# A wavelet tokeniser at the head of a four-layer kernel: gate products moved to TensorE, transfers merged, statistics deferred

### What is the reference?

```python
for _ in range(3):
    cur, h, v, d = _dwt2(cur)
    details.append((h, v, d))
aw = sigmoid(cur.reshape(B, -1) @ Wa + ba)
rec = cur * aw[:, :, None]
for (h, v, d), (Wd, bd) in zip(reversed(details), det_params):
    flat = stack([h, v, d], axis=1).reshape(B, -1)
    w = softmax(flat @ Wd + bd, axis=-1)
    rec = _idwt2(rec, h * w[:, 0], v * w[:, 1], d * w[:, 2])
h = concatenate([rec, txt], axis=1)
h = h + L0_attn(layernorm(h))      # the attention normalises once more
```

### What was edited?

The gate weights come in one transfer, with the contraction on the partitions. Every 128 columns of the detail values are transposed by TensorE, copied to SBUF by ScalarE and multiplied with a slice of the weights that holds all 16 partition positions; VectorE picks each partition's own position out of the result. In the two larger levels of the rebuilding ScalarE scales two bands and GpSimd adds and subtracts them. The image goes out in three transfers; batch 0 comes back by two, the other seven together by three. Only batch 0's statistics stay in the tokeniser; those of batch 1 stand in the start of the attention, those of batches 2 to 7 in its first batch. The scale of two normalisations in a row is one power: (var (1 + eps) + eps^2)^-0.5.

The core of the diff; the inputs' new layout is left out:

```diff
+    G1, G2, G3 = 3 * n1 // 128, 3 * n2 // 128, 4 * n3 // 128
+    NG = (G1 + G2 + G3) // 4
+    NTURN = 6
...
+        det1 = sb("det1", [128, 3, n1])
+        det2 = sb("det2", [128, 3, n2])
+        low3 = sb("low_band", [128, 4, n3])
+        a3 = low3[:, 0, :].rearrange("p (r c) -> p r c", r=2)
+        det = [det1[:, :, :], det2[:, :, :], low3[:, 1:4, :]]
...
+        def det_of(g):
+            c = 4 * g
+            return 1 + c // 8 if c < G1 else 4 if c + 4 <= G1 + G2 else 5
+        def chunk(c):
+            if c < G1:
+                return det1[:, :, :].rearrange("p j n -> p (j n)")[:, 128 * c:128 * c + 128]
+            if c < G1 + G2:
+                c -= G1
+                return det2[:, :, :].rearrange("p j n -> p (j n)")[:, 128 * c:128 * c + 128]
+            c -= G1 + G2
+            return low3[:, :, :].rearrange("p j n -> p (j n)")[:, 128 * c:128 * c + 128]
+        def weights(c):
+            if c < G1:
+                return 112, 48, wd[:, 48 * c:48 * c + 48], c == 0, c == G1 - 1
+            if c < G1 + G2:
+                return 64, 48, wd[:, 48 * c:48 * c + 48], c == G1, c == G1 + G2 - 1
+            at = 48 * (G1 + G2) + 64 * (c - G1 - G2)
+            return 0, 64, wd[:, at:at + 64], c == G1 + G2, c == G1 + G2 + G3 - 1
...
             rows = ins["x"].rearrange("(p r) c -> p r c", r=RB)
+            for i in range(4):
+                sync.dma_start(img[:, 4 * i:4 * i + 4, :], rows[:, 4 * i:4 * i + 4, :]).then_inc(img_in[i], 16)
+            h0_rows = h0.rearrange("(p r) c -> p r c", r=RB)
+            sync.wait_ge(image_ready, 1)
+            sync.dma_start(h0_rows[:, 0:8, :], out[:, 0:8, :]).then_inc(h0_half, 16)
+            sync.wait_ge(image_ready, 2)
+            sync.dma_start(h0_rows[0:16, 8:16, :], out[0:16, 8:16, :]).then_inc(h0_first, 16)
+            sync.dma_start(h0_rows[16:128, 8:16, :], out[16:128, 8:16, :]).then_inc(h0_rest, 16)
+            sync.wait_ge(h0_half, 16)
+            sync.wait_ge(h0_first, 16)
+            sync.dma_start(sh.h[:, 0:2, :], h0[0:2 * TT, :].rearrange("(t p) c -> p t c", p=TT)).then_inc(h_first, 16)
+            sync.wait_ge(h0_rest, 16)
+            later = h0[IMG:B * IMG, :].rearrange("(b q) c -> q b c", q=IMG)
+            for t in range(2):
+                sync.dma_start(sh.h[:, NT + t:NTILES:NT, :], later[t * TT:(t + 1) * TT]).then_inc(sh.h_rest, 16)
             sync.wait_ge(sh.weights_in, 48)
...
+            for n in range(3):
+                cols, r0, r1 = ((64, 0, 4), (128, 0, 4), (128, 4, 8))[n]
+                lv = 1 if n == 0 else 0
+                part = slice(r0 * cols, r1 * cols)
+                hi = (hi2 if lv else hi1)[:, 2 * r0:2 * r1, :]
+                a, b = (e[lv][:, part].rearrange("p (r c) -> p r c", c=cols) for e in (e1, e2))
+                pool.wait_ge(e_ready, n + 1)
+                g.tensor_tensor(hi[:, 0:8:2, :], a, b, ALU.add)
+                g.tensor_tensor(hi[:, 1:8:2, :], a, b, ALU.subtract).then_inc(hi_ready, 1)
+            pool.wait_ge(h_done, 1)
+            g.tensor_tensor(sh.rs[:, 0:NT], sh.rs[:, 0:NT], sh.mhalf[0:TT, 0:NT], ALU.pow)
...
+            act.dma_start(gb[:, :], ins["gb"].partition_broadcast(128)).then_inc(gb_in, 16)
+            act.dma_start(wd[:, :], ins["wd"]).then_inc(wd_in, 16)
             act.dma_start(sh.cols[:, :, :], ins["cols"]).then_inc(sh.weights_in, 16)
+            for i in range(4):
+                act.wait_ge(img_in[i], 16)
             act.dma_start(sh.h[IMG - 2 * TT:TT, 2:NTILES:NT, :], ins["txt"].rearrange("b q c -> q b c")).then_inc(txt_in, 16)
             act.dma_start(sh.w[:, 0:3, :, :], ins["w"][:, 0:3, :, :]).then_inc(sh.weights_in, 16)
             act.dma_start(sh.rows[:, :, :], ins["rows"].partition_broadcast(TT)).then_inc(sh.weights_in, 16)
+            act.dma_start(sh.w[:, 3:, :, :], ins["w"][:, 3:NW, :, :]).then_inc(sh.late_weights_in, 16)
+            act.dma_start(sh.w_last[:, :, :, :], ins["w"][:, NW:, :, :]).then_inc(sh.late_weights_in, 16)
+            for g in range(NG):
+                act.wait_ge(turn_done, g + 1)
+                nc.scalar.activation(turned[:, g, :], psG[g % NTURN][:, :], ACT.Copy).then_inc(turn_out, 1)
             act.wait_ge(z_ready, 1)
             nc.scalar.activation(ez[:, 0:1], z[:, 0:1], ACT.Exp, scale=-1.0)
             nc.scalar.activation(ez[:, 1:10], z[:, 1:10], ACT.Exp).then_inc(exp_done, 1)
+            act.wait_ge(ez_ready, 1)
+            for lv, part in ((1, slice(0, n2)), (0, slice(0, n1 // 2)), (0, slice(n1 // 2, n1))):
+                w = 4 if lv else 7
+                nc.scalar.activation(e1[lv][:, part], det[lv][:, 1, part], ACT.Copy, scale=ez[:, w + 1:w + 2])
+                nc.scalar.activation(e2[lv][:, part], det[lv][:, 2, part], ACT.Copy,
+                                     scale=ez[:, w + 2:w + 3]).then_inc(e_ready, 1)
+            act.wait_ge(h0_half, 16)
+            act.wait_ge(h0_first, 16)
+            act.dma_start(sh.h[0:IMG - 2 * TT, 2, :], h0[2 * TT:IMG, :]).then_inc(h_first, 16)
+            act.wait_ge(h0_rest, 16)
+            act.dma_start(sh.h[0:IMG - 2 * TT, NT + 2:NTILES:NT, :],
+                          h0[IMG:B * IMG, :].rearrange("(b q) c -> q b c", q=IMG)[2 * TT:IMG]).then_inc(sh.h_rest, 16)
...
         def _(pe):
+            def dot(g):
+                pe.wait_ge(turn_out, g + 1)
+                for i in range(4):
+                    at, n, w, first, last = weights(4 * g + i)
+                    r = nc.tensor.matmul(psD[:, at:at + n], turned[:, g, 128 * i:128 * i + 128], w, start=first,
+                                         stop=last, skip_group_check=True)
+                return r
+            pe.wait_ge(ident_ready, 1)
+            pe.wait_ge(wd_in, 16)
+            for g in range(NG):
+                pe.wait_ge(det_ready, det_of(g))
+                if g >= NTURN:
+                    pe.wait_ge(turn_out, g - NTURN + 1)
+                for i in range(4):
+                    r = nc.tensor.transpose(psG[g % NTURN][:, 128 * i:128 * i + 128], chunk(4 * g + i), sh.ident[:, :])
+                r.then_inc(turn_done, 1)
+                if g > 0:
+                    dot(g - 1)
+            dot(NG - 1).then_inc(dots_done, 1)
             pe.wait_ge(group_ready, 1)
+            pe.wait_ge(dots_ready, 1)
+            nc.tensor.matmul(psZ[:, 0:10], group[:, :], dots[:, :], start=True, stop=True).then_inc(summed, 1)
...
+                r = [v.tensor_tensor(dt[:, 0], s_[:, 0:rows:2, :], s_[:, 1:rows:2, :], ALU.subtract),
+                     v.tensor_tensor(dt[:, 1], d_[:, 0:rows:2, :], d_[:, 1:rows:2, :], ALU.add),
+                     v.tensor_tensor(dt[:, 2], d_[:, 0:rows:2, :], d_[:, 1:rows:2, :], ALU.subtract)]
+                last = v.tensor_tensor(approx, s_[:, 0:rows:2, :], s_[:, 1:rows:2, :], ALU.add)
+                dve.drain()
+                return r, last
...
+            v.tensor_reduce(own[:, :], sh.ident[:, :].rearrange("p (b q) -> p q b", b=B), AX.X, ALU.add)
...
+            for r in analysis(img, 16, 256, a1[:, :, :], det[0])[0]:
+                r.then_inc(det_ready, 1)
+            analysis(a1, 8, 128, a2[:, :, :], det[1])[0][2].then_inc(det_ready, 1)
+            analysis(a2, 4, 64, a3, det[2])[1].then_inc(det_ready, 1)
+            dve.wait_ge(dots_done, 1)
+            v.tensor_tensor(prod[:, :, :], psD[:, 0:160].rearrange("p (o q) -> p o q", q=16),
+                            own[:, :].unsqueeze(1).to_broadcast([128, 10, 16]), ALU.mult)
+            dve.drain()
+            v.tensor_reduce(dots[:, :], prod[:, :, :], AX.X, ALU.add).then_inc(dots_ready, 1)
             dve.wait_ge(summed, 1)
+            v.tensor_tensor(z[:, :], psZ[:, 0:10], gs[:, :], ALU.mult)
...
+            r.then_inc(ez_ready, 1)
             dve.drain()
             v.tensor_scalar(z[:, :], ez[:, :], -1.0, None, ALU.mult)
...
+                hi = (d if n is None else hi1 if n else hi2)[:, 2 * r0:2 * r1, 0:cols]
...
+                rows = 2 * (r1 - r0)
+                v.scalar_tensor_tensor(lo[:, 0:rows:2, :], dt[0], w(0), rec, ALU.mult, ALU.add)
+                v.scalar_tensor_tensor(lo[:, 1:rows:2, :], dt[0], nw(0), rec, ALU.mult, ALU.add)
+                if n is None:
+                    v.tensor_scalar(dt[1], dt[1], w(1), None, ALU.mult)
+                    dve.drain()
+                    v.scalar_tensor_tensor(hi[:, 0:rows:2, :], dt[2], w(2), dt[1], ALU.mult, ALU.add)
+                    v.scalar_tensor_tensor(hi[:, 1:rows:2, :], dt[2], nw(2), dt[1], ALU.mult, ALU.add)
+                else:
+                    dve.wait_ge(hi_ready, n + 1)
                 dve.drain()
                 v.tensor_tensor(dst[:, :, 0:2 * cols:2], lo, hi, ALU.add)
...
+            synthesis(a3, det[2], 1, 0, 2, 32, a2)
             dve.drain()
+            synthesis(a2[:, :, :], det[1], 4, 0, 4, 64, a1, 0)
             dve.drain()
             for half in range(2):
```

(163 more changed lines are left out.)

13 lines of the change are left out of this document (removed).

### Where does the old version spend its time?

One profiled execution on the slowest core, in us unless ns is written; L12 is line 12 of the kernel. 1 busy time (PEld: TensorE's weight loads), 2 busy tenths in 40 slices (PEclk: granted clock), 3 DMA queues, 4 the chain that ended last, 5 costly groups with the idle time before them and its releaser, 6 DMA issues. The chain is left out here.

```text
span 2228.4 us, 32244 instructions
## 1 busy us (share of the span) xinstructions
PE 1791.9 (80%) x9490; PEld 1172.1 (53%) x9490; DVE 1134.6 (51%) x3610; ACT 746.4 (33%) x1845; POOL 538.0 (24%) x761
## 2 busy tenths in 40 slices
PE   0039999998897989977884999748998998983998
PEld 0014444443564667755552776515665666652676
DVE  4437767675325576655542344336665666640111
ACT  0004444444231125421221111027665666631211
POOL 0040101000301012221212333204444454531122
PEclk9999999999998889989996999959999999995999
DMA  8435445451940000043111121031000010002341
GB/s 170 141 75 90 95 81 103 80 88 35 360 169 0 1 1 1 1 202 120 30 33 34 58 63 59 23 111 67 15 26 21 26 26 20 20 19 60 135 145 62
DMA packets 82997, 159.48 MB, mean 72 GB/s; under 512 B 24374, under 2 KB 66245, under 8 KB 78127
## 3 DMA queue, kind: packets, MB, share of 16 engines
q1 hardware_dynamic: 61081, 131.96, 21.5%
q0 software_dynamic: 19872, 19.73, 3.4%
q10 hardware_dynamic: 1893, 5.99, 0.9%
HBM read 96.20 MB, written 64.62 MB: 72 GB/s over the span
## 5 line engine op out<-in xcount | busy, mean ns | idle before, releaser
L2371 POOL TENSOR_SCALAR l_P<-l_P,l_ri 111x111 f32<-111x111 f32 (+1 forms) x256 | 177.5, 710 | 215.2 <-DVE l_ri L2540 214.9
L2630 ACT ACTIVATE l_P<-l_S,l_nm 111x111 f32<-111x111 f32 (+2 forms) x384 | 179.3, 471 | 37.6 <-DVE l_nm L2533 37.3
L666 ACT ACTIVATE PT<-psT 111x666 f32<-111x666 f32 x192 | 139.3, 726 | 155.8 <-PE psT L747 155.4
L567 DVE TENSOR_REDUCE mx<-psS 111x2 f32<-111x666 f32 x192 | 159.7, 848 | 25.9 <-PE psS L732 25.9
L758 PE MATMUL psO<-PT,vS 111*32 111x333 f32 x768 | 147.6, 463 | 0.1
L2750 PE MATMUL l_psP<-ident,l_P 111*111 111x111 f32 x768 | 104.7, 274 | 31.9 <-DVE l_PT L2549 26.7
L2750 PEld LDWEIGHTS l_psP<-ident,l_P 111*111 111x111 f32 x768 | 91.6, 182 | 62.9 <-issue 34.8
L2533 DVE CUSTOM_DVE_ANT_0 l_S<-l_psA,l_am 111x111 f32<-111x111 f32 (+1 forms) x256 | 79.1, 331 | 76.3 <-PE l_psA L2736 59.4
L2147 PE MATMUL t_psH<-expert_w,t_xT 128*128 x224 | 103.1, 605 | 1.5 <-DVE t_xT L2081 1.2
L534 POOL TENSOR_TENSOR low<-raw,high 128x333 f32<-128x333 f32 x32 | 28.6, 893 | 307.8 <-DVE high L579 307.8
L2170 PE MATMUL t_psY<-expert_w,t_hT 128*128 x448 | 101.6, 380 | 0.9 <-DVE t_yb L2097 0.7
(11 more groups left out here) (394 smaller groups left out, 3752.5 us busy)
## 6 DMA issues: line engine op xcount, KB each, us to landing
xs_scratch<-zeros SPq DMA_DIRECT2D x30, 896.0 KB, 23.8
expert_w<-in_moe_dram SPq DMA_DIRECT2D x8, 2048.0 KB, 24.9
c_w<-in_moe_dram SPq DMA_DIRECT2D x16, 1024.0 KB, 7.4
qs<-halves_scratch SPq DMA_DIRECT2D x128, 83.5 KB
ks<-halves_scratch SPq DMA_DIRECT2D x128, 83.5 KB, 4.0
halves_scratch<-high SPq DMA_DIRECT2D x32, 167.0 KB, 4.2
halves_scratch<-low SPq DMA_DIRECT2D x32, 167.0 KB, 4.7
c_xb<-xs_scratch SPq DMA_DIRECT2D x8, 667.3 KB
```

Of the source, the lines that this page charges most:

```text
L567: v.tensor_reduce(mx[J % 2][:, t, c:c + 65:64], psS[s % 2][0:TT, :, 0:T], AX.X, ALU.max, negate=True).then_inc(max_done, 1)
L666: s_.activation(PT[jp % 2][:, :, a, :], psT[0:TT, :, 0:T], ACT.Exp).then_inc(exp_done, 1)
L2371: r = g.tensor_scalar(Pt, Pt, ri[:, c % 2, 2 * t + half:2 * t + half + 1], None, ALU.mult)
L2630: s_.activation(P[c % 4][:, half, at(t):at(t + 1)], Sm[:, half, at(t):at(t + 1)], ACT.Exp, bias=nm[:, c % 2, i:i + 1], scale=-1.0, accum_o ...
```

### How long did it take before?

| what | before |
|---|---|
| measured time | 2230.97 us |
| the profiled execution's own time | 2230.21 us |
| its span | 2228.4 us |
| PE busy | 1791.9 us (80%) |
| DVE busy | 1134.6 us (51%) |
| ACT busy | 746.4 us (33%) |
| POOL busy | 538.0 us (24%) |

### Did it help?

Change in run time: -2.5%.

The changed kernel takes 2173.63 us (median of 4 runs, 2172.63 to 2177.61) against 2231.2 us before: a ratio of 0.9745, 95% interval 0.9728 to 0.9762, so 57.6 us less. The profiled execution took 2174.06 us.

The account below looks back on a forecast made before the run. The prediction took the serial chain ahead of the first attention as the bound: 2231 - 68 + 3 = 2166 us, named as 2163 for a possibly early clock rise, range 2149 to 2178.

Parts of the forecast that it names:

- a serial head: Ahead of the first attention the kernel is a serial chain, so what is cut there should come off the end.
- Dots: Gate products on TensorE: 8 groups of four transposes and four two-pass products, 3.1 us each, 25 in all, ending at 40.
- The gates: After the dots: picking the own row adds 0.6 us to the gates' 3.5 us, so they are ready at 44 us.
- a clock that might rise: TensorE's clock rising early makes products faster, up to 10 us more off; 2163 us named instead of 2166.
- the synthesis should take 12 us: Rebuilding of the image after the gates: 12 us instead of 17.4, with high bands on ScalarE and GpSimd, ending at 56.
- a case in which the kernel gets slower: Statistics hold up the first batch's steps and GpSimd's additions VectorE, giving back over 68 us: about 2240 us, chance 0.01.
- one round of statistics, one power and the change of stage make 3 us: End of the tokeniser, after batch 0 is back: 3 us, so first normalisation at 67 us, 68 us earlier.
- Out and back: Two stores, one load of batch 0 and their landings after the rebuilding: 8 us instead of 16.4, ending at 64.
- The attention: Seven rounds of statistics, about 1.7 us each on VectorE, now inside the attention; gaps there, so 3 us charged.
- my sum of 2166 us: Whole kernel: 2231 us less 68 for the earlier first normalisation, plus 3 given back in the attention.

### Why was the prediction right in its total and wrong in two of its steps?

**The main cause.** The kernel became 57.6 us faster chiefly because its serial head lost two waits. One is for gate weights that were loaded eight times: the old kernel without these loads (its products read the image instead) took 2210.55 us instead of 2230.43, 19.9 us less. The other is for the later batches' loads and statistics ahead of the first attention: with these put back into the tokeniser, and everything else of the change kept, the kernel took 2195.64 us instead of 2173.63, 22.0 us more. A third part was read in the traces and not tried alone: store and reload of batch 0 fell from 16.4 to 9.6 us; that the fewer queued transfers did it is not shown.

**Right: a serial head, so what is cut shows at the end.** The prediction held that the part ahead of the first attention is one chain. The attention's first scores come 55.9 us earlier (106.06 us instead of 161.99) and the span is 56.1 us shorter.

**Dots: right, the term too large.** I put TensorE's work on the gate products at 25 us, ending at 40. It took 20.4, ending at 35.52. The transposes cost what was predicted, 1.08 us for four; the eight passes of four products took 1.78 us instead of 2.0, and a group's transposes began before the last products had ended, so that groups followed every 2.45 us. The gates took 3.9 us where 4.1 had been counted. The 3 us that I took off the sum for a clock that might rise did not come: the rows that the sum used, the two-pass product at 56.4 us and the transposes at 140.5, already had a granted clock of 1.00, the upper of its two levels, and so had the dots of the changed kernel.

**Wrong: "the synthesis should take 12 us".** For the rebuilding of the image I took GpSimd's additions as work taken off VectorE that runs beside it. The rebuilding stayed at 17.5 us. GpSimd started them while VectorE rebuilt the lowest level, and six operations of VectorE that take 0.25 to 0.29 us alone took 0.73 to 1.35. With the additions on VectorE itself the rebuilding took 15.65 us. I had named this contention, but only as part of a case in which the kernel gets slower, and did not charge it in the sum. The Trainium skill, "SBUF — State Buffer", section "Who interferes with whom", says that a VectorE instruction with two SBUF inputs contends with a GpSimd instruction that reads SBUF; the trace agrees, with 1.18 us instead of 0.28. The Trainium skill, "SBUF — State Buffer", section "Summary: rules for kernel authors", says that of such a pair the second one to issue fully blocks until the first finishes; the trace agrees, as that operation, issued 0.17 us after an addition, ended 0.08 us after it. One of the six, a scaling that reads one tile and a per-partition scalar, was held up too, 0.73 us instead of 0.25.

**Wrong: "one round of statistics, one power and the change of stage make 3 us".** It was 10.2 us. The statistics and the power took 2.8 us of the 3 counted, but the next stage began only when SyncE's queue was through, and SyncE sat in the issue of the later batches' loads until 76.24 us. These were taken as deferred; their landing was, their issue was not. With one of them on ScalarE's queue that queue waited instead (17.2 us) and the kernel took 2177.73 us; with each split into 96 and 15 rows the issues took 2.0 us, the first normalisation came at 70.04, and the kernel took 2163.05 us. The reason is the 111 rows: as such the loads ran at 71 GB/s and a DMA share of 0.20, split at 215 GB/s. The Trainium skill, "DMA: Bandwidth & Descriptors", section "Why a DMA increments its semaphore by 16 and not by 1", says that a transfer runs on the largest number of engines up to 16 that divides the slowest dimension of both sides; for 111 that gives 3 and for 96 it gives 16. The trace agrees: 3/16 is 0.19.

**Out and back: right.** For storing and reloading batch 0, 8 us were estimated and 9.6 measured.

**The attention: right in sum, by luck.** For the later batches' statistics inside the attention I charged 3 us. From the first normalisation to the first scores it takes 2.3 us longer; with the large loads split, and the statistics still deferred, it took 27.05 us against 26.99 before, so these 2.3 go with the slow loads. The first two batches take 4.4 us longer than before (48.0 and 46.7 instead of 44.8 and 45.5); with the statistics back in the tokeniser they took 44.9 and 45.5, so this is the price of the statistics. The fourth and sixth batch gave back 1.8 and 3.0 us. Behind the first batch those are the two in which the granted clock is below 1.00 in both kernels (windows: stretch, length, busy times of PE, PEld, DVE, ACT and POOL, granted clock, DMA share, GB/s). The fourth, sixth, first and second batch before:

```profile
307.50:361.40 53.90, 49.32 (x300) 23.33 (x298) 33.95 (x81) 22.38 (x35) 4.57 (x6) 0.91 0.41 77
406.80:460.60 53.80, 49.24 (x300) 23.19 (x298) 33.98 (x82) 22.30 (x35) 4.57 (x6) 0.90 0.42 77
171.80:216.60 44.80, 44.65 (x283) 21.48 (x281) 29.59 (x63) 21.29 (x32) 3.57 (x4) 0.95 0.53 97
216.60:262.10 45.50, 45.28 (x302) 21.66 (x298) 33.97 (x82) 22.04 (x35) 4.57 (x6) 1.00 0.49 92
```

and after:

```profile
256.20:308.30 52.10, 49.65 (x300) 23.49 (x298) 33.93 (x82) 22.40 (x35) 4.58 (x6) 0.90 0.46 79
353.70:404.50 50.80, 48.41 (x300) 22.73 (x298) 33.73 (x81) 22.12 (x35) 4.57 (x6) 0.93 0.46 81
116.10:164.10 48.00, 46.16 (x283) 21.93 (x281) 36.51 (x108) 21.29 (x32) 7.78 (x9) 0.92 0.42 88
164.10:210.80 46.70, 45.30 (x300) 21.60 (x298) 35.15 (x85) 22.03 (x34) 5.42 (x7) 1.00 0.48 89
```

Deferral is not what shortened them: with the statistics back in the tokeniser they took 50.9 and 50.7 us, while the old kernel without its loads of gate weights kept 53.9 and 53.7. Why they are shorter at the same work stays open. So the deferred statistics cost more than charged, and batches in which they do nothing paid for it.

**How the errors balance.** Faster dots gave 4.5 us more than summed; the rebuilding fell 5.5 short, out and back 1.6, the stage's end 7.2. That leaves 9.8 us of missing gain against my sum of 2166 us, less about 1 us in the attention: 2175, measured 2173.63. That is 10.6 us over the 2163 I named and 4.4 under the end of my range at 2178; without the 4.5 us that the dots gave beyond the sum it would have stood at that end.

### What carries over to other kernels?

In this kernel the tokeniser ended not with its last computation (69.3 us) but when SyncE had issued its last transfer (76.2 us). Before deferring a load, ask how long its issue takes, and look at its row count: 96 + 15 rows instead of 111 were worth 10.6 us of this kernel. Work handed from VectorE to GpSimd was not free here: while GpSimd added, VectorE's small operations took up to 1.35 us instead of 0.28. Price such a hand-over as a wait of VectorE first. And where weights are loaded once per image, look at the loads before the arithmetic: the multiplication moved to TensorE saved 1.4 us, the loads 19.4.

### What was not expected of the hardware?

- Two 777 KB loads of 111 partitions, 1 KB a piece: the first issue took 0.26 us, the second 12.5 us on the same queue and 17.2 us on the other one. Split by rows, all four issues together took 2.0 us.
- GpSimd's additions of two SBUF tiles (1.26 to 1.31 us each) stretched VectorE's operations of 0.28 us to 1.2 us, one after the other, each ending with one of the additions.
- The first normalisation of the attention, three operations beside GpSimd's fills, took 3.84 us in the changed kernel and 2.07 us before and with the statistics put back; the same operations take 1.05 us later in the attention. TensorE's first transpose came 3.9 us after its start in both kernels, though the change no longer lets it wait for the fills: in the changed kernel it waited for that normalisation. Why the normalisation took 3.84 us stays open.
